# A prologue reordered: token transposes ahead of weight products, the top-k search and the selection moved between other work

### What does this kernel compute?

```python
nq = rms(x @ w_cq, g_q);  ckv = rms(x @ w_ckv, g_kv)
q  = [nq @ w_dq_nope, rope(nq @ w_dq_rope)]            # 16 heads
k1 = [ckv @ w_dk_nope, rope(x @ w_krope) / 16];  v1 = ckv @ w_dv
idx = sort(top_k(x @ w_imp, 32));  sel = x[idx]          # per sequence
ks = rope(sel @ w_selk);  vs = sel @ w_selv
kw = rope(x @ w_wink);    vw = x @ w_winv
out = g0*attn(q,k1,v1,causal) + g1*attn(q,ks,vs) + g2*attn(q,kw,vw,causal)
x = x + out @ w_proj            # x in the products above is layernorm(x)
x = x + moe(layernorm(x))       # 64 experts, routing by sorted groups
```

### What was edited?

The loads of the constants and three small weights are issued first, with a semaphore of their own, and TensorE and VectorE wait for these alone ahead of the tokens. The weight products and their copy go behind the importance product, and ScalarE runs one small copy at its start. On VectorE the search and the ranks go ahead of the first rotation; the selection goes between the rotations of the tiles, and its products on TensorE go behind the key transposes of tiles 1 and 2.

```diff
+        loads_first = [(cst[:], consts), (wcat[:], w_cat), (wgate[:], w_gate), (wimp[:], w_imp)]
         loads = [
-            (cst[:], consts), (wcat[:], w_cat), (wgate[:], w_gate), (dqn, dqn_t), (dkn, dkn_t), (wimp[:], w_imp),
+            (dqn, dqn_t), (dkn, dkn_t),
...
             sp.dma_start(xres[:, 0:TT], tokens[:, 0:TT]).then_inc(ld_x.sem, 16)
+            for dst, src in loads_first:
+                sp.dma_start(dst, src).then_inc(ld_first.sem, 16)
             sp.wait_ge(zero_done.sem, 2)
...
 # ScalarE
-            act.wait_ge(ld_w.sem, 16 * len(loads))
             act.wait_ge(zero_done.sem, 5)
-            act.wait_ge(pe_abs.sem, 1)
-            act.activation(wq.rearrange("p (h d) -> p h d", h=NH)[:, :, 0:KVL],
-                           bank(0)[0:QL, :].rearrange("p (h d) -> p h d", h=NH), ACT.Copy).then_inc(act_abs.sem, 1)
+            act.activation(kstok[:, 0, 0:1], kstok[:, 0, 0:1], ACT.Copy)
...
+            def abs_out():
+                act.wait_ge(ld_w.sem, 16 * len(loads))
+                act.wait_ge(pe_abs.sem, 1)
+                act.activation(wq.rearrange("p (h d) -> p h d", h=NH)[:, :, 0:KVL],
+                               bank(0)[0:QL, :].rearrange("p (h d) -> p h d", h=NH), ACT.Copy).then_inc(act_abs.sem, 1)
...
             imp_out(0)
+            abs_out()
             nq_out(0)
...
 # TensorE
-            pe.wait_ge(ld_w.sem, 16 * len(loads))
-            pe.wait_ge(cast_done.sem, 2)
-            for h in range(NH):
-                mm = pe.matmul(bank(0)[0:QL, h * KVL:(h + 1) * KVL], dqn[:, h * QL:(h + 1) * QL],
-                               dkn[:, h * KVL:(h + 1) * KVL], start=True, stop=True)
-            mm.then_inc(pe_abs.sem, 1)
-            pe.wait_ge(act_abs.sem, 1)
...
+            pe.wait_ge(ld_first.sem, 16 * len(loads_first))
             xnT_in(0)
...
             imp_in(0)
+            pe.wait_ge(ld_w.sem, 16 * len(loads))
+            pe.wait_ge(cast_done.sem, 2)
+            for h in range(NH):
+                mm = pe.matmul(bank(0)[0:QL, h * KVL:(h + 1) * KVL], dqn[:, h * QL:(h + 1) * QL],
+                               dkn[:, h * KVL:(h + 1) * KVL], start=True, stop=True)
+            mm.then_inc(pe_abs.sem, 1)
             pe.wait_ge(imp_read.sem, imp_read.at(0, 1))
             nq_in(0)
...
             pe.wait_ge(act_k1.sem, act_k1.at(0, 1))
+            pe.wait_ge(act_abs.sem, 1)
             q_in(0, 0, 0, 0)
...
                     tk_in(0, t)
+                    if t == 1:
+                        key_in(0)
+                    else:
+                        selT_in(0)
...
             v1_in(0, 0, 0)
-            key_in(0)
-            selT_in(0)
...
 # VectorE
-            dve.wait_ge(ld_w.sem, 16 * len(loads))
+            dve.wait_ge(ld_first.sem, 16 * len(loads_first))
             dve.tensor_copy(identb[:], ident).then_inc(cast_done.sem, 1)
             dve.tensor_copy(maskb[:], K("mask")).then_inc(cast_done.sem, 1)
-            dve.tensor_scalar(gq[:, 1:2], gq[:, 0:1], float(KD) ** -0.5, None, ALU.mult).then_inc(gq_ready.sem, 1)
...
             roots(step)
+            dve.wait_ge(ld_w.sem, 16 * len(loads))
+            dve.tensor_scalar(gq[:, 1:2], gq[:, 0:1], float(KD) ** -0.5, None, ALU.mult).then_inc(gq_ready.sem, 1)
             gates(step, 0)
-            for t in range(TT):
-                if t == 0:
-                    dve.wait_ge(k1_ready.sem, k1_ready.at(0, 1))
-                rope_heads(0, t)
             dve.wait_ge(imp_read.sem, imp_read.at(0, 1))
             for _ in range(KEEP // 8):
                 top_round(step)
+            dve.wait_ge(k1_ready.sem, k1_ready.at(0, 1))
             ranks(step, 0)
-            one_hot(step, 0)
-            selT_out(0)
+            for t in range(TT):
+                rope_heads(0, t)
+                if t == 1:
+                    one_hot(step, 0)
+                if t == 2:
+                    selT_out(0)
```

More of the change, by code:

```diff
@@ L294, in build @@
         ident = K("ident")
+        ld_first = flag("ld_first")
         ld_x, ld_x_others, ld_w, ld_later, ld_e = flag("ld_x"), flag("ld_x_others"), flag("ld_w"), flag("ld_later"), flag("ld_e")
```

### Where does the old version spend its time?

How to read it: one execution, slowest core, us unless ns; L and a number is a source line. 1 busy time by engine, 2 the same in 40 slices (tenths; PEclk the granted TensorE clock), 3 DMA queues, 4 the chain that set the end, 5 groups by cost and what they waited for, 6 DMA issues and landing times.

```text
span 2287.2 us, 44111 instructions
## 1 busy us (share of the span) xinstructions
PE 2134.6 (93%) x15920; PEld 1468.7 (64%) x15920; DVE 1738.7 (76%) x3916; ACT 1341.8 (59%) x3489; POOL 1079.5 (47%) x873
## 2 busy tenths in 40 slices
PE   5799999999999999999999999999999979995899
PEld 3566666666666666667666666666666634442898
DVE  4457768986888688868877887798778749948565
ACT  2466666666666666666666666666666558774000
POOL 1344555545554455545544454455445537875000
PEclk9799999999999999999999999999999989998899
DMA  4000000000000000000000000000000063432775
GB/s 112 1 1 1 1 6 4 2 4 6 4 2 3 6 4 1 4 6 4 1 4 8 1 1 4 8 2 1 4 8 1 2 189 151 173 141 95 240 229 165
DMA packets 35111, 91.41 MB, mean 40 GB/s; under 512 B 6032, under 2 KB 11792, under 8 KB 34640
## 3 DMA queue, kind: packets, MB, share of 16 engines
q1 hardware_dynamic: 21456, 52.94, 7.4%
q10 hardware_dynamic: 13440, 35.66, 3.9%
HBM read 47.43 MB, written 39.58 MB: 38 GB/s over the span
## 4 chain that ended last, share of the span: by engine, by line
PE 56%; DVE 24%; issue 7%; ACT 7%; POOL 3%; DMA 1%; SPq 1%; DVEq 0%; ACTq 0%; POOLq 0%
PE banks L983 11%; PE banks L1001 8%; PE banks L1019 5%; ACT prob L651 5%; PE banks L1348 4%; DVE nmax L1518 4%; PE banks L1276 4%; PE banks L1282 3%; POOL prob L461 3%; PE banks L894 3%; PE banks L898 2%; DVE ra L1401 2%; DVE pTe L1537 2%; PE banks L905 2%; PE banks L944 1%
## 5 line engine op out<-in xcount | busy, mean ns | idle before, releaser
L461 POOL TENSOR_TENSOR prob<-prob,rec 128x768 f32<-128x768 f32 (+3 forms) x480 | 625.0, 1303 | 551.9 <-DVE rec L1527 551.8
L651 ACT ACTIVATE prob<-banks,nmax 128x384 f32<-128x384 f32 (+3 forms) x960 | 507.9, 537 | 213.7 <-DVE nmax L1518 211.3
L1518 DVE TENSOR_REDUCE nmax<-banks 128x2 f32<-128x768 f32 (+3 forms) x512 | 417.1, 815 | 92.1 <-PE banks L983 90.3
L1001 PEld LDWEIGHTS banks<-cst,prob 128*128 128x128 f32 x2496 | 289.2, 141 | 191.0 <-issue 120.4
L1001 PE MATMUL banks<-cst,prob 128*128 128x128 f32 x2496 | 355.6, 274 | 26.3 <-POOL prob L461 24.3
L983 PE MATMUL banks<-k1T,qT 128*128 128x128 f32 (+3 forms) x1024 | 374.7, 448 | 0.0
L983 PE MATMUL banks<-k3T,qT 128*128 128x128 f32 (+3 forms) x1024 | 360.1, 433 | 0.0
L467 POOL TENSOR_TENSOR qk<-ra,rb 128x512 f32<-128x512 f32 x128 | 172.8, 1350 | 197.1 <-DVE rb L1403 197.1
L983 PEld LDWEIGHTS banks<-k3T,qT 128*128 128x128 f32 x1024 | 185.0, 191 | 101.6 <-issue 61.2
L1527 DVE RECIPROCAL rec<-den 128x2 f32<-128x2 f32 x512 | 81.1, 158 | 202.9 <-ACT prob L651 181.5
L651 ACT ACTIVATION_READ_ACCUMULATOR prob<-banks,nmax 128x1 f32 x960 | 195.2, 203 | 0.0
(11 more groups left out here) (295 smaller groups left out, 4082.6 us busy)
## 6 DMA issues: line engine op xcount, KB each, us to landing
hidden_dram<-v ACTq DMA_DIRECT2D x32, 512.0 KB, 2.6
hidden_dram<-pTo ACTq DMA_DIRECT2D x32, 512.0 KB, 2.6
qk<-hidden_dram SPq DMA_DIRECT2D x22, 512.0 KB, 3.9
k3T<-hidden_dram SPq DMA_DIRECT2D x22, 512.0 KB, 3.8
pTo<-hidden_dram SPq DMA_DIRECT2D x20, 512.0 KB, 3.5
x2dram<-attT SPq DMA_DIRECT2D x8, 256.0 KB, 2.0
wide<-in_w_up SPq DMA_DIRECT2D x1, 1024.0 KB, 4.9
wide<-in_w_gt SPq DMA_DIRECT2D x1, 1024.0 KB, 7.0
```

The source lines that it names most:

```text
L461: pool.tensor_tensor(p, p, rec[:, u % 2].unsqueeze(2).to_broadcast([P, 2, span(u)]), ALU.mult)\
L651: ins = act.activation(probs(u)[:, a], score_tiles(u)[:, a], ACT.Exp, bias=nmax[:, u % 2, a:a + 1], accum_out=den[:, u % 2, a:a + 1])
L1001: mm = pe.transpose(turn_tiles(u)[:, a, tile(kb)], probs(u)[:, a, tile(kb)], ident)
L1518: dve.tensor_reduce(nmax[:, u % 2], score_tiles(u), AX.X, ALU.max, negate=True).then_inc(maxed.sem, 1)
```

### What were the times without the change?

| What | Value |
|---|---|
| Median of 3 runs | 2289.5 us (2289.44 to 2289.7) |
| Profiled execution: its own time, its span | 2288.99 us, 2287.2 us |
| Busy share of the span: PE, DVE, ACT, POOL | 93%, 76%, 59%, 47% |
| Mean granted TensorE clock | 0.986 of full speed |
| TensorE's weight products (L834) in the prologue | 12.52 us to 17.81 us (5.29 us) |
| First attention scores of the first group (L983) | 81.10 us |
| Granted clock in 50-60, 60-70, 70-80, 80-90 us | 0.98, 0.50, 0.50, 0.83 |

### What was expected?

The prediction took the some 80 us before the first attention group, where single engines wait for one another, as all that changes; 9.6 us (front) + 1.7 us (middle) = 11.3 us gained gives 2278.2 us, within 2274 to 2282.

### Faster or slower?

Change in run time: -0.45%.

| What | Before | After |
|---|---|---|
| Median | 2290.55 us (6 runs) | 2280.36 us (6 runs, 2278.97 to 2283.43) |
| Ratio | | 0.9955, 95% interval 0.9942 to 0.9968 |
| Profiled execution: time, span | 2288.99, 2287.2 us | 2281.67, 2279.9 us |
| Token transposes start | 19.86 us | 10.39 us |
| First rotation starts | 40.83 us | 32.10 us |

The account below looks back on a forecast made before the run.

Parts of the forecast that it names:

- the front: Start of the stretch before attention: token turning on TensorE can start near 10.3 us instead of 19.86, 9.6 us gained.
- The weight products fit their gap: TensorE ahead of the turned latents: 5.29 us of products fall into 4.79 us idle, about 0.5 us lost again.
- The search in VectorE's gap: Search and ranks, 8.9 us, move into VectorE's 7.90 us gap before the first rotation, which starts about 1.0 us late.
- The selection stays serial: The selection's 4.8 us stay serial, since the third and fourth rotations queue behind it on VectorE.
- the last tile's turning and the values: Work hidden under the search before comes into the open behind the rotations, at 6.2 us.
- the middle: From 51.77 us to the product at 65.48: 13.7 us becomes 4.8 + 6.2 + 1.0 = 12.0, gaining 1.7 us.
- The named way to end slower: TensorE's lower clock through tile stage and into first group costs over 11 us, perhaps 2291 us; slower had chance 0.02.
- the gain would appear whole in the total: Nothing after the stretch before the first attention group is touched, so its gain or loss shows whole in the total.

### Why was the prediction right, and which of its terms was mis-sized?

**The main cause is the front.** The forecast took 9.6 us from it, since the normalised tokens were ready at 10.2 us but turned only at 19.86 us, behind nine loads, the weight products and their copy. Measured: the transposes start at 10.39 us, 9.47 us earlier. In the kernel before, TensorE spent these 9.47 us waiting for the loads (to 12.52 us), on the weight products (to 17.81 us) and waiting for their copy (to 19.86 us); what each of the three is worth alone was not run. With the front changed alone the kernel took 2281.37 us against 2290.32 us, 8.95 us less, of the 10.71 us that the whole change gained on that chip.

**The weight products fit their gap as forecast.** About 0.5 us of the gain was to be lost again, because 5.29 us of products meet 4.79 us of idle time. 0.37 us was lost.

**A load off the path that the forecast had not listed by itself.** Before, a table load of 1.28 us stood between the weight products and their copy, in this line of the timeline of the kernel before; in the kernel after it runs at 0.74 us, long before anything waits for ScalarE.

```profile
17.91 1.28 ACT L544 ACT_TABLE_LOAD   x1 [17.91 <-PE banks L834]
19.21 0.59 ACT L544 ACTIVATE wide<-banks 96x512 f32<-96x512 f32 x1
```

It is part of the 9.47 us, not on top of them. The Trainium skill (ScalarE: Activation LUTs, section What ACT_TABLE_LOAD costs) gives about 1283 ns for one such load; the 1.28 us here agree.

**The search in VectorE's gap: right.** The search for the selected tokens, put ahead of the first rotation, was to make that rotation about 1.0 us late. It starts 8.73 us earlier where the transposes start 9.47 us earlier, so 0.74 us late.

**The selection stays serial: right in size.** 4.8 us were counted for it between the rotations. From the first rotation's start to the fourth one's end the profile had 11.02 us before and 16.05 us after, 5.03 us more. That the two sizes agree is in part chance: the granted clock was 0.68 in 35 to 40 us of this profile. In a second profile of the same kernel, with 1.00 there, the stretch took 14.90 us, 3.88 us more.

**The term that failed: "6.2 us" for the last tile's turning and the values.** This work had been hidden under the search and ended 6.2 us behind the rotations; the forecast brought it into the open at that size. In the kernel after, 8.9 us lie between the end of the fourth rotation (48.15 us) and the product with the selected tokens (57.06 us), and 8.4 us in a second profile of the same kernel (47.00 to 55.37 us). The 6.2 us came from a stretch with a granted clock of 0.98; in the kernel after it was 0.50 from 50 to 65 us, after TensorE had waited 3.08 us for the last rotation. The eight value products of the window branch took 1.91 us there instead of 1.06 us, which is this line of the kernel before:

```profile
55.14 1.06 PE L915 MATMUL banks<-wide,xnT 128*128 128x128 f32 x8
```

The second profile has these two lines at the ends of the piece (end of the fourth rotation, product with the selected tokens):

```profile
46.58 0.42 DVE L1411 TENSOR_TENSOR rb<-qk,cst 128x256 f32<-128x256 f32 x1
...
55.37 0.80 PE L926 MATMUL banks<-wide,selT 128*32 128x384 f32 x2 [0.82 <-issue]
```

With TensorE given unused products in its idle stretches the clock stayed at 1.00 until 55 us, the same piece took 6.25 us (47.16 to 53.41 us), and the whole kernel 2276.11 us, 3.5 us less than the change on the same chip. So the path was read rightly and the level of the clock along it was not.

**What the middle brought: the size came out partly by luck.** Moving the search and the selection was to bring 1.7 us. With the front changed alone the kernel took 2281.37 us, and the whole change is 1.76 us faster by the medians, with overlapping intervals. The traces do not confirm the forecast's sum. The product with the selected tokens starts at 57.06 and 55.37 us in two profiles of the change and at 56.39 us with the front alone: 0.7 us later in one, 1.0 us earlier in the other, and the clock was lowered ahead of it in all three. With unused products that hold the clock at 1.00 up to this product in every order (the whole change on one chip, the other two on another), the middle brings 1.3 us there (54.67 us with the front alone, 53.41 us with the change). Within it the search is the winning part, 3.3 us (54.67 to 51.39 us), and the selection between the tiles gives 2.0 us back (51.39 to 53.41 us), because the third and fourth rotations queue behind it: the fourth ends at 47.16 us with it and at 43.04 us without. In the total of the timed runs this give-back was not seen; with the search moved and the selection left at the end, without unused products, the kernel took 2279.67 us, the same as the change.

**The named way to end slower** was that pauses at each tile leave TensorE at its lower clock through the tile stage and well into the first group, at a cost of over 11 us. It came in part, at a smaller price: the unused products won back 3.5 us, and at the entry to the first group, with a granted clock of 0.50 in 70 to 75 us, the second unit's scores come 8.30 us earlier although the first unit's come 8.88 us earlier, a loss of 0.6 us.

**That the gain would appear whole in the total** held nearly: of 8.1 us at the last addition to the residual before the expert part 7.3 us were left at the end of the span, and in the second profile 9.7 us of 9.9 us.

### What carries over to other kernels?

In a stretch where engines wait for one another, look first for a wait that gathers more than its consumer needs; here one semaphore for nine loads, and the weight products with their copy, held TensorE back by 9.5 us. When hidden work is moved into the open, price it at the clock that TensorE will have there: the same products cost 1.06 us or 1.91 us by it. Filling a gap of one engine (here with the search) paid in the traces, and the work behind it started only 0.74 us late; putting the selection between the tiles made two rotations wait.

### What did the runs show of the hardware?

TensorE's clock fell in stretches of short transposes with pauses between them: in the kernel after, the four transposes at 34.93 us, behind a pause of 2.15 us, and those at 49.64 us, behind 3.08 us, took 1.09 us each time, where four take 0.66 us at 39.22 us. It did not fall each time: with the front changed alone, four transposes behind a pause of 2.09 us took 0.63 us, and the clock fell about 2 us after them. Two profiles of the same kernel differed: in one the granted clock was 0.68 in 35 to 40 us, in the other 1.00; the fourth rotation ended 1.15 us later in the first, and the first attention scores came 2.2 us later. The first short products came at different times too: two key products (L896) took 0.81 us at 31.98 us in one profile and still 1.19 us at 32.60 us in the other. The Trainium skill (TensorE: Matmul & The Clock Gate, Part 1, section What's actually happening) says that the number of slow products at a kernel's start differs from one execution to another; these two profiles agree.

At the start of the span the products were as slow as at the lower level while the profile's granted clock still read 1.00: four token transposes took 1.09 us at 10.39 us, as four transposes did at 61.97 us, where it read 0.50, against 0.66 us at 39.22 us. The durations first became short at about 31 us in the kernel after. The granted clock at the start of a profile should therefore be checked against the duration of a known product.
